# Convolution attention and column scan: VectorE copies k for five groups instead of two, and group 2's convolution runs in one piece

## The edit

VectorE now copies k of groups 1, 2 and 3 too, and SyncE issues no DMA for them. Group 2's `conv_qk` is no longer split around `conv_v(0)`, which follows it. The high weights of v are made ahead of group 0's copies and their low part behind `lo(2)`. ScalarE evacuates q and k of group 2 ahead of v of group 0. VectorE makes group 2's copies ahead of `lo_v(0)`. TensorE does scores 1 ahead of `conv_v(1)`.

```diff
@@ -71,7 +71,7 @@
 
 
 BY_POOL = (0, 1, NG - 1)
-K_BY_VECTOR = (0, NG - 1)
+K_BY_VECTOR = (0, 1, 2, 3, NG - 1)
 
 def build(nc, x_rows, x_taps, w_conv, w_scan, bias_row, out):
     with ExitStack() as ctx:
@@ -592,13 +592,14 @@
             hi(2, 2)
             evac_qk(1, 1)
             normalise(3, 3, 0)
+            evac_qk(2, 2)
             evac_v(0, 0)
             hi(3, 3)
             act.wait_ge(qk_scales, 1)
 
             def step(g, s, quarter):
                 s2 = s % 2
-                if exists(g + 2):
+                if g and exists(g + 2):
                     evac_qk(g + 2, (s + 2) % 4)
                 if g == NG - 1:
                     evac_v(g, s2)
@@ -846,15 +847,18 @@
             dve.wait_ge(wmax_inv, 1)
 
 
-            def split_weights(cols, done):
+            def high_weights(cols):
                 nc.vector.tensor_scalar(wh[:, :, cols], wt[:, :, cols], wm[:, 4:5], W_TOP, ALU.mult, ALU.mult).then_inc(wh_ok, 1)
-                if done == 1:
-                    link(nc.vector.tensor_scalar(w_scale[:], wm[:, 4:5], W_TOP, None, ALU.mult))
+
+
+            def low_weights(cols, done):
                 dve.wait_ge(wh_ok, done)
                 nc.vector.scalar_tensor_tensor(wlo[:, :, cols], wt[:, :, cols], w_scale[:], wh[:, :, cols], ALU.mult,
                                                ALU.subtract).then_inc(split_ok, 1)
 
-            split_weights(for_qk, 1)
+            high_weights(for_qk)
+            link(nc.vector.tensor_scalar(w_scale[:], wm[:, 4:5], W_TOP, None, ALU.mult))
+            low_weights(for_qk, 1)
             def lo(g, s):
                 if g == 0:
                     dve.wait_ge(hi0_first, 1)
@@ -919,10 +923,11 @@
             qk_factor()
             qk_bias()
             lo(1, 1)
+            high_weights(for_v)
             copy_hi(0, 0)
             k_to_q(0, 0)
-            split_weights(for_v, 2)
             lo(2, 2)
+            low_weights(for_v, 2)
 
 
             def row_max(g, s):
@@ -941,6 +946,9 @@
 
             copy_hi(1, 1)
             row_max(0, 0)
+            k_to_q(1, 1)
+            copy_hi(2, 2)
+            k_to_q(2, 2)
             lo_v(0, 0)
 
             def step(g, s, quarter):
@@ -956,10 +964,11 @@
                     lo_exp(g - 1, 1 - s2, slice(0, 1 if g == NG - 3 else 2))
                 if g == 0:
                     lo(3, 3)
-                    copy_hi(2, 2)
                     return
                 if exists(g + 2):
                     copy_hi(g + 2, (s + 2) % 4)
+                    if g == 1:
+                        k_to_q(3, 3)
                 if exists(g + 3):
                     lo(g + 3, (s + 3) % 4)
                 if 2 <= g < NG - 3:
@@ -1260,7 +1269,8 @@
             conv_qk(0, 0)
             conv_qk(1, 1)
             scores(0, 0, 0)
-            conv_qk(2, 2, lambda: conv_v(0, 0))
+            conv_qk(2, 2)
+            conv_v(0, 0)
             pe.wait_ge(identb_ok, 1)
 
             def step(g, s, quarter):
@@ -1269,10 +1279,10 @@
                     return
                 if g == 0:
                     shifted_scores(0, 0, 0)
-                    conv_v(1, 1)
                     return
                 if g == 1:
                     scores(g, s, quarter)
+                    conv_v(1, 1)
                 if exists(g + 2):
                     conv_qk(g + 2, (s + 2) % 4)
                 if not isinstance(g, int) or g >= 2:
```

## The program it belongs to

```python
q = _conv_same(X, Wq, bq)
k = _conv_same(X, Wk, bk)
v = _conv_same(X, Wv, bv)
scores = jnp.einsum('bhqf,bhkf->bhqk', q, k)
attn = jax.nn.softmax(scores, axis=-1)
return jnp.einsum('bhqk,bhkf->bhqf', attn, v)
...
x = x + _L0_conv_ref(_gn(x), L0_conv_Wq, L0_conv_bq, L0_conv_Wk, L0_conv_bk, L0_conv_Wv, L0_conv_bv)
x = x + _L1_conv_ref(_gn(x), L1_conv_w, L1_conv_b)   # g = relu(conv_col(xcol + h) + b), column after column
```

## The kernel as it stood

| what | before |
| --- | --- |
| time, median of 3 runs | 129.95 us (129.39 to 130.67) |
| profiled execution, its own time | 129.73 us |
| its span on the slowest core | 127.6 us (other cores from 125.8) |
| TensorE busy | 116.1 us (91%) |
| VectorE busy | 94.8 us (74%) |
| ScalarE busy | 89.2 us (70%) |
| GpSimd busy | 49.7 us (39%) |
| chain that ended last: PE / DVE / DMA / issue | 75% / 12% / 5% / 3% |
| granted TensorE clock on that core | 0.988 |

### One profiled run, no edit

The page is one execution under the profiler, slowest core; times in us unless marked ns, Lnnn a source line. Parts: engine busy times, 40 slices in busy tenths (PEclk is TensorE's granted clock), DMA queues, the critical chain, the costliest instruction groups (busy, mean ns, idle before and its releaser), DMA issues.

```text
span 127.6 us, 4999 instructions; the slowest of 8 cores (125.8 to 127.6 us)
## 1 busy us (share of the span) xinstructions
PE 116.1 (91%) x2139; PEld 82.7 (65%) x1968; DVE 94.8 (74%) x405; ACT 89.2 (70%) x165; POOL 49.7 (39%) x93
## 2 busy tenths in 40 slices
PE   2957889969988999899899999999999999999991
PEld 2913436646847769687367777777777777777760
DVE  5888988585999699968776766666676666677662
ACT  7206896968987969984089696895959689596500
POOL 6992968732427383953152013130311313022200
PEclk9999999999999999999999999999999999999995
DMA  4999602111111111100000001001010100101101
GB/s 105 204 281 320 212 6 69 49 51 49 31 36 54 36 31 36 41 5 0 5 0 3 5 0 48 0 5 42 5 42 3 48 0 5 45 5 42 48 0 42
DMA packets 5354, 6.41 MB, mean 50 GB/s; under 512 B 1074, under 2 KB 3700, under 8 KB 5332
## 3 DMA queue, kind: packets, MB, share of 16 engines
q1 hardware_dynamic: 5140, 5.90, 16.2%
q0 software_dynamic: 192, 0.20, 0.6%
HBM read 3.57 MB, written 1.08 MB: 36 GB/s over the span
## 4 chain that ended last, share of the span: by engine, by line
PE 75%; DVE 12%; DMA 5%; issue 3%; SPq 2%; ACT 1%; DVEq 0%; ACTq 0%
PE ps_qk L1106 10%; PE ps_t L1372 7%; PE ps_s L1372 7%; PE ps_v L1057 6%; DMA wtb<-w_conv 5%; PE ps_o L1372 4%; PE ps_qk L1372 4%; PE ps_x L1372 4%; PE ps_v L1372 4%; PE ps_o L1057 3%; PE ps_s L1319 2%; PE ps_t L1166 2%; SPq L289 2%; PE ps_t L1319 2%; PE ps_t L1179 2%
## 5 line engine op out<-in xcount | busy, mean ns | idle before, releaser
L394 POOL TENSOR_TENSOR qkl<-qk,qq 128x512 f16<-128x512 f32 x8 | 9.8, 1225 | 14.2 <-ACT qk L554 12.1
L478 POOL TENSOR_TENSOR xrl<-xr,xrh 128x128 f16<-128x128 f32 x7 | 2.9, 420 | 24.3 <-ACT xr L635 24.3
L1405 PEld LDWEIGHTS <-wsh 128*128 128x128 f16 x127 | 12.2, 96 | 0.0
L1397 PEld LDWEIGHTS <-wsh 128*128 128x128 f16 x127 | 12.1, 95 | 0.0
L931 DVE TENSOR_REDUCE nmax<-ps_s 128x8 bf16<-128x1024 f32 x8 | 9.7, 1217 | 2.0 <-PE ps_s L1138 1.9
L635 ACT ACTIVATE xlh<-xo,affine 64x128 f16<-64x128 f32 x15 | 9.1, 606 | 1.2 <-DVE affine L754 0.9
L481 POOL TENSOR_TENSOR xll<-xl,xlh 128x136 f16<-128x136 f32 x7 | 3.1, 442 | 14.5 <-ACT xl L635 14.5
L635 ACT ACTIVATE xl<-xo,affine 64x128 f32<-64x128 f32 x14 | 8.5, 605 | 0.2
L1057 PE MATMUL ps_v<-wh,xh 128*128 128x64 f16 x96 | 8.1, 194 | 0.5 <-DVE wlo L854 0.5
L665 ACT ACTIVATE res<-xo,wtb 64x128 f32<-64x128 f32 x16 | 8.2, 515 | 0.3
L1372 PE MATMUL ps_s<-blank,wsl 128*128 128x256 f16 x30 | 8.1, 270 | 0.0
(11 more groups left out here) (349 smaller groups left out, 518.7 us busy)
## 6 DMA issues: line engine op xcount, KB each, us to landing
raw<-x_taps SPq DMA_DIRECT2D x8, 256.0 KB, 8.2
out<-og SPq DMA_DIRECT2D x8, 132.0 KB, 1.7
xo<-x_rows SPq DMA_DIRECT2D x3, 256.0 KB, 3.0
qq<-qkl SPq DMA_DIRECT2D x16, 32.0 KB, 1.9
kk<-kk SPq DMA_DIRECT2D x12, 32.0 KB, 1.8
kl<-qkl SPq DMA_DIRECT2D x10, 32.0 KB, 1.8
wtb<-w_conv SPq DMA_DIRECT2D x1, 289.0 KB, 6.6
xo<-x_rows SPq DMA_DIRECT2D x2, 128.0 KB, 5.6
```

The costliest lines, as they stand in the source:

```text
L394: nc.gpsimd.tensor_tensor(qkl[s][:], qk[s % 2][:], qq[s][:], ALU.subtract).then_inc(qkl_done, 1)
L1397: nc.tensor.ldweights(wsh[:, 0, :])
L1405: nc.tensor.ldweights(wsh[:, 0, :])
```

## Forecast, written ahead of the run

TensorE was taken to bound the attention stage; 0.6 us of closed waits plus the 1.10 us gap gave 1.7 us, shrunk to 1.6 us, so 128.4 us was forecast, range 127.3 to 129.7.

## On the chip

New time over old: 1.0224, so slower.

The changed kernel took 132.48 us (median of 4 runs, 132.18 to 133.39) beside 129.69 us (129.39 to 130.67) for the kernel before on the same chip: ratio 1.0224, 95% interval 1.0179 to 1.0269. It is slower by 2.8 us. The prediction was 128.4 us.

A forecast was written before the change was run, and what follows sets the result against it.

The forecast's parts named there:

- What the three pairs of copies cost VectorE, 0.60 us each, and that they fit into its slack: VectorE, attention stage: three more pairs of k copies cost 0.60 us each and fit into its slack.
- The rival: Groups 1 to 3: slowed copies make low parts of v and exponentials 0.5 us late each, 130.3 us; no separate chance.
- GpSimd's subtraction of group 2 some 0.8 us sooner, the queue free, the low part's move sooner: Group 2's low part: subtraction about 0.8 us sooner, SyncE's freed queue another 0.9 us, so the move some 1.7 us sooner.
- the 1.10 us gap: TensorE's gap before the scores of group 2, laid to a late low-part move; its 1.10 us counted as gain.
- The gain of 1.6 us: Whole kernel: 1.7 us sum shrunk slightly to 1.6 us, nothing taken for long DMA issues moving.
- The sum: TensorE up to group 2's scores: 0.6 us from closed waits ahead plus the 1.10 us gap, 1.7 us.

The follow-up runs named there:

- the four kernels made from the changed one: Changed kernel with: GpSimd waiting for group 2's k copies, 128.88 us; that k by DMA, 128.70; copies behind `lo_v(0)` and `lo(3)`, 130.90; ten blank matmuls, 131.14.

## Looking back

### Why the prediction was wrong

The prediction was 128.4 us and faster; the kernel took 132.48 us, slower by 2.8 us. The main cause: VectorE's copy of k of group 2 ran beside GpSimd's work, was held for 2.31 us instead of 0.29, and TensorE idled 2.46 us behind it. With GpSimd made to wait for that copy, and nothing else altered, the kernel took 128.88 us.

- **What the three pairs of copies cost VectorE, 0.60 us each, and that they fit into its slack: this step failed.** The price was read from a pair at 16.67 us with GpSimd idle for most of it. The pair of group 2 fell beside GpSimd's subtraction and its scaling of the next input, and took 2.62 us; with that overlap removed it took 0.67 us. Slack was the wrong question as well. What counted was what stood behind the copy: v's low part of group 0, which frees the bank that TensorE's next convolution of v needs. The kernel before had a row for the hold: VectorE's scaling of v's weights, started at 17.30 us beside GpSimd's subtraction (17.12 us, 1.16 us long), took 1.13 us, while the changed kernel, which does it at 15.53 us, needs 0.35. The first two lines are of the kernel before, the third is of the changed one.

```profile
17.12 1.16 POOL L394 TENSOR_TENSOR qkl<-qk,qq 128x512 f16<-128x512 f32 x1 [0.73 <-ACT qk L554]
17.30 1.13 DVE L850 TENSOR_SCALAR wh<-wtb,wm 128x192 f16<-128x192 f32 x1
...
15.53 0.35 DVE L851 TENSOR_SCALAR wh<-wtb,wm 128x192 f16<-128x192 f32 x1
```

- **The rival: copies beside GpSimd's subtraction are slowed, low parts come late, 0.5 us each, 130.3 us.** The right mechanism at a fifth of its size: each late part was priced at 0.5 us, and TensorE's one wait for v's low part was 2.46 us. No row stood behind the 0.5 us; the copy ended only when GpSimd's run of two instructions, 1.90 us together, was over.
- **The clock was left out.** A wait of TensorE was counted for its own length only. On five of eight cores the clock fell to its lower level in it or soon after it, 0.50 of full speed on the slowest core from 24 to 28 us. With ten matmuls on blank data in the wait the clock stayed full everywhere and the kernel took 131.14 us, so this was about 1.3 of 3.6 us.
- **GpSimd's subtraction of group 2 some 0.8 us sooner, the queue free, the low part's move sooner: right.** The subtraction started at 22.26 instead of 23.14 us (0.7 us sooner if counted from the evacuation of group 0), and the low part's first move was issued at 23.50 instead of 25.25 us. No k move stood in the queue, and the 1.10 us gap in front of the scores of group 2 was gone. Being sooner also brought that subtraction onto the copy.
- **The gain of 1.6 us: too large even without the hold.** Without the overlap the kernel was faster than before by 0.7 us, with group 2's k by DMA by 0.9 us. The first gain is barely clear of the noise (95% interval of the ratio 0.9925 to 0.9999), and its profiled execution shows none by group 7 (31.30 us from the evacuation of group 0, against 31.23 before). The sum took the gap of one core: from group 0's evacuation to group 4's that core needed 16.60 us, the others 15.84 to 16.62, median of all 16.38. And it took the gap as gone, while other waits took its place: with group 2's k by DMA the scores of group 2 still waited 0.63 us and those of group 4 0.80 us on the slowest core, and the median to group 4 was 15.58 us. That is 0.8 us at group 4 where 1.7 was forecast, and 0.47 us at group 7 (30.76 against 31.23).

The Trainium skill, "SBUF — State Buffer", section "SBUF: two separate sides", says that VectorE (in its two-port modes, or with two SBUF inputs) and GpSimd share one pair of ports under an exclusive lock, and that whoever starts second is fully blocked for the whole instruction of the first. The trace agrees on the block: 2.31 us against 0.29. A subtraction of two SBUF operands fits the lock by single instructions, in both directions: it waited for GpSimd's subtraction, got in before GpSimd's scaling, and the scaling took 1.28 us instead of 0.75. The copy does not fit it, and there the measurement decides: it was held through two GpSimd instructions in a row, 1.16 and 0.75 us, and its record begins 0.26 us ahead of the first of them; whether it had asked for the ports by then no row tells, and why it was not let in between the two is open.

The Trainium skill, "TensorE: Matmul & The Clock Gate", section "What's actually happening", says that TensorE's clock is set by how busy it has been lately. That agrees with the full clock that the extra matmuls kept. Three cores had the same wait, 2.42 to 2.47 us, and kept 1.00 all the same; what decided between the cores was not tested and stays open.

### What to carry to other kernels

Before giving VectorE another SBUF copy, look at what GpSimd runs at that moment, and price the copy by GpSimd's whole unbroken run of work, not by its own 0.3 us. Then look at what stands behind it on VectorE: a hold of 2.31 us cost 3.6 us in front of v's low part, with the clock in it, and one of 2.23 us on an input that TensorE wanted later cost it no wait. Read a gap on all cores before counting it as a gain, and count a new TensorE wait with the clock that may fall after it.

### What the runs showed of the hardware

- The hold takes copies in SBUF (0.29 to 2.31 us), subtractions of two SBUF operands (`xl`, 0.68 to 2.23 us) and a scaling of the weights (0.35 to 1.13 us). Copies and subtractions are not held alike. Beside two GpSimd instructions without a pause a copy ended 0.14 to 0.16 us behind the second (24.31 after 24.16 us; 26.16 after 26.02 us), while a subtraction was let in after the first and made the second wait (1.20 to 1.28 us instead of 0.75).
- Beside the same kind of GpSimd work the maximum over PSUM kept its length: 1.20 us from 19.17 us, with GpSimd's subtraction running from 19.68 us.
- GpSimd issuing its own DMAs did not hold a copy: group 2's first copy took 0.28 us at 21.68 us, inside the issues of 21.14 to 22.24 us.
- A wait of 2.4 us lowered TensorE's clock on five of eight cores and not on three. In the four kernels made from the changed one the waits in this stretch were 1.2 us or shorter, and the clock stayed at 1.00 on all cores.
